# Each kept group of four gathers waits for the landing of the group before it

## The chip, the cores and the metric

One NeuronCore of a Trainium2 chip runs the whole program. The metric is the device time of one execution in microseconds (us). Engines are named as in the profile: PE (TensorE), DVE (VectorE), ACT (ScalarE), POOL (GpSimd), SP (SyncE); a "q" behind a name is the engine's sequencer, its instruction queue.

## What is computed

A stack of four graph layers over N = 6250 nodes with 128 features and E = 100000 edges that are sorted by destination. The change lies in the first one, which is two attention convolutions (GAT) in a row:

```
h = x @ W_node + b_node
for l in range(2):
    g = h @ W[l];  s = (g * a_src[l]).sum(-1);  d = (g * a_dst[l]).sum(-1)
    e = leaky_relu(s[src] + d[dst], 0.2)
    ex = exp(e - segment_max(e, dst)[dst]);  alpha = ex / segment_sum(ex, dst)[dst]
    h = segment_sum(g[src] * alpha[:, None], dst) + bias[l]
x = layernorm(x + h)
```

The three layers behind it (a GCN, a relational attention and a gated one) gather rows of nodes too, with functions of their own.

## The kernel before

**Groups.** The edges are cut into tiles of 128 and groups of GT = 4 tiles, 196 groups in all. For each edge the row of its source node (128 floats, 512 bytes) is needed. One indirect DMA, issued by POOL, gathers the 128 rows of one tile (64 KB), so a group takes four. Rows are needed only when the attention weights are known, yet their place is known from the start; so the kernel gathers them ahead of need. They land in `stash`, a ring of KEEP = 7 groups in SBUF, and SP stores each group from there to `edge_v` in HBM (256 KB), from where the sums reload it.

**Stages.** The program is a row of stages; each is a block in which the five engines run their own lists of instructions and which ends when all are done. Seven of them call `keep_gathers`, each with its own share of the 196 groups of a layer:

- preparing (L633 to L639): 24 groups; 12 others were gathered in the stage before by a function of its own (`gather_early`, L397)
- logits of layer 0 and 1 (`gat_logits`, L994): 79 and 76 groups. DVE, ACT and PE meanwhile loop over all 196 groups and make e; ACT loads the node numbers of each group (256 KB)
- softmax (`segment_softmax`, L1164): 11 and 10 groups
- sums (`gat_sums`, L1466): the last 70 and 110 groups. Meanwhile SP reloads all groups in order into `e_values`, DVE weights the rows (L1567) and makes one-hot matrices (L1568), PE adds them up per node (L1597). The loop has 208 visits, 12 more than there are groups, and a short chain on DVE and ACT finishes the stage.

Layer 0 gathers from the input x, layer 1 from `gat_tab`, which a stage between them writes.

**What sets the order of the gathers.** In `keep_gathers` POOL runs through its groups. Group j uses slot k = j % 7 of the ring. From the eighth group on it waits until the store that emptied the slot has landed (`s_st`). Then it increments `s_turn`, which nobody waits for here, and issues the four gathers; each adds 16 to `s_land[k]` as it lands, so a group adds 16 * GT = 64. Nothing else makes POOL wait.

**SP's queue.** In preparing, logits and softmax SP stores the groups in order (`keep_rows`, L271): it waits for 64 more on `s_land[k]` and issues the store at L269. In the preparing stage four short lists of stores of other tables stand behind it (L622 to L628). In the sums SP's list mixes reloads and stores:

```
for j in range(live):
    while c < min(3 * j + LOADED, first + j - 2):
        bring(c)
        c += 1
    keep_store(sp, first + j, j // KEEP, j % KEEP, k_land, k_st)
```

`bring(c)` (L1539) waits until DVE has used the buffer (LOADED = 4 of them), for groups of this stage also until the group's store has landed, and reloads group c. So SP reloads three groups for each kept one, until it has caught up with the gathers.

Of the kernel before, what the change touches and what calls it, by code (L numbers as in the profile page):

```python
# [37 lines left out]
GT = 4  # L38
# [14 lines left out]
KEEP = 7  # L53
# [35 lines left out]
def build(nc, A, out):  # L89
    top = ExitStack()  # L90
    with top:
# [161 lines left out]
        def gather_group(pool, rows, tab, edges, s_land):  # L253

            for t in range(GT):
                pool.indirect_dma_start(rows[:, t, :], None, tab[:, :], bass.IndirectOffsetOnAxis(ap=edges[:, t:t + 1], axis=0)).then_inc(s_land, 16)  # L256

        def keep_gathers(pool, tab, first, n, s_land, s_st):

            for j in range(n):  # L260
                r, k = j // KEEP, j % KEEP
                if r > 0:
                    pool.wait_ge(s_st[k], r * 16)
                pool.sem_inc(s_turn, 1)
                gather_group(pool, stash[:, k, :, :], tab, src_g[:, (first + j) * GT:(first + j + 1) * GT], s_land[k])

# [270 lines left out]
        with phase() as st:  # L537
# [68 lines left out]
            with nc.Block() as block:  # L606
# [25 lines left out]
                @block.gpsimd  # L632
                def _(pool):  # L633
                    g = nc.gpsimd
                    g.iota(tcol_i[:, :], pattern=[[1, TC]], base=0, channel_multiplier=TC).then_inc(s_io, 1)
                    g.iota(viota_i, pattern=[[1, VT]], base=0, channel_multiplier=0).then_inc(s_io, 1)
                    g.iota(vch_i[:, :], pattern=[[VR, RC]], base=0, channel_multiplier=1).then_inc(s_io, 1)
                    g.iota(pid_i[:, :], pattern=[[0, 2]], base=0, channel_multiplier=1).then_inc(s_io, 1)
                    keep_gathers(pool, A["x"], KEPT_FIRST, KEPT_PREP - KEPT_FIRST, k_land, k_st)  # L639
# [354 lines left out]
        def gat_logits(l):  # L994
# [5 lines left out]
            with phase() as st:  # L1000
# [27 lines left out]
                with nc.Block() as block:  # L1028
                    @block.gpsimd
                    def _(pool):  # L1030
                        nc.gpsimd.iota(pid_i[:, :], pattern=[[0, 1]], base=0, channel_multiplier=1).then_inc(s_pid, 1)
                        pool.wait_ge(s_pid, 1)
                        nc.gpsimd.tensor_copy(pid[:, :], pid_i[:, :]).then_inc(s_pid, 1)
                        pool.wait_ge(s_pid, 2)
                        keep_gathers(pool, gat_src(l), first, last - first, k_land, k_st)
# [128 lines left out]
        def segment_softmax(name, x, heads, last_max=None, aside=None, kept=None):  # L1164
# [12 lines left out]
            with phase() as st:  # L1177
# [31 lines left out]
                with nc.Block() as block:  # L1209
# [19 lines left out]
                    @block.gpsimd  # L1229
                    def _(pool):  # L1230
                        if aside is not None:
                            aside(pool, st)
                        if kept is not None:
                            keep_gathers(pool, kept[0], kept[1], kept[2] - kept[1], k_land, k_st)
# [1561 lines left out]
```

## Time and profile before

| | us |
|---|---|
| median of three runs | 6007.62 |
| lowest and highest of them | 6000.64, 6010.25 |
| the profiled execution's own time | 6002.55 |
| its span, from the first instruction to the last | 6000.7 |

| engine | busy us | share of the span |
|---|---|---|
| PE | 3534.7 | 59% |
| DVE | 3585.2 | 60% |
| ACT | 1535.2 | 26% |
| POOL | 4171.4 | 70% |

Most of POOL's busy time is gathers. The page counts 736 + 784 of them in the seven stages of the change, 48 early ones, and 2400 in the three later layers. A gather's time on POOL is the writing of its descriptors, not the transfer: that ends later, at the landing. Shares of the whole span say little here, since the stages differ: what counts is, in each stage, which engine ends last and what it waits for. The stages of the change lie between 91 and 2229 us of the span.

### The profile page before, as it was taken

What the parts mean: (1) busy time and instruction counts of PE and PEld (TensorE: products, weight loads), DVE (VectorE), ACT (ScalarE), POOL (GpSimd) and SP (SyncE); (2) the same over time, 40 slices, a digit from 0 to 9 for tenths busy, and PEclk for the clock granted to TensorE, in tenths of its full rate; (3) what the DMA queues carried; (4) which work ended last, traced back from release to release, by engine and by line L of the source; (5) the groups of instructions that cost most, each with busy time, mean ns of one, the idle gap of its engine ahead of it and who ended that gap; (6) DMA issues with size and microseconds to landing.
All of it is one profiled execution on the core that took longest, in us unless ns stands there. A gap on an engine that the chain in (4) does not pass through costs nothing. (4 is left out here: it accounts for less than half of the span.)

```text
span 6000.7 us, 104124 instructions
## 1 busy us (share of the span) xinstructions
PE 3534.7 (59%) x29332; PEld 2950.0 (49%) x29332; DVE 3585.2 (60%) x10985; ACT 1535.2 (26%) x3920; POOL 4171.4 (70%) x4416
## 2 busy tenths in 40 slices
PE   4666266566354443444554699999975862333446
PEld 2555255455354333344454477777754752333434
DVE  4499477699573234444454788888878952222335
ACT  0377001377100011000000555555540140000004
POOL 6677777377777746777776577777776457777772
PEclk8655599755596556666666899999997986666668
DMA  5588478488575544666672466666654722222221
GB/s 164 159 243 242 141 242 243 130 242 242 160 247 178 153 124 131 164 170 183 186 201 69 138 206 207 207 206 207 207 146 118 205 83 53 53 53 53 53 53 36
DMA packets 564730, 944.25 MB, mean 157 GB/s; under 512 B 122023, under 2 KB 226112, under 8 KB 563600
## 3 DMA queue, kind: packets, MB, share of 16 engines
q0 software_dynamic: 140576, 316.92, 21.2%
q1 hardware_dynamic: 263779, 403.40, 20.7%
q10 hardware_dynamic: 159840, 217.27, 12.2%
q8 instruction: 279, 4.57, 0.3%
q14 instruction: 256, 2.09, 0.1%
HBM read 703.64 MB, written 235.53 MB: 157 GB/s over the span
## 5 line engine op out<-in xcount | busy, mean ns | idle before, releaser
L256 POOL DMA_INDIRECT s_rows<-rel_tab,src_v x832 | 810.0, 974 | 270.2 <-issue 246.5
L256 POOL DMA_INDIRECT stash<-gat_tab,src_g x784 | 778.1, 993 | 251.7 <-issue 238.0
L256 POOL DMA_INDIRECT gcn_rows<-gcn_tab,src_g x784 | 751.0, 958 | 248.0 <-issue 236.9
L256 POOL DMA_INDIRECT ggn_rows<-ggn_tab,src_g x784 | 745.0, 950 | 248.2 <-issue 242.4
L256 POOL DMA_INDIRECT stash<-in_x,src_g x736 | 737.5, 1002 | 237.0 <-issue 223.3
L1597 PE MATMUL e_psb<-tmp,e_oh 128*128 x3328 | 540.5, 323 | 539.5 <-DVE e_oh L1568 461.6
L1597 PEld LDWEIGHTS e_psb<-tmp,e_oh 128*128 128x128 f32 x3328 | 484.2, 226 | 596.1 <-issue 596.0
L2117 PE MATMUL gcn_pso<-gcn_rows,gcn_oh 128*128 x1952 | 425.3, 391 | 523.8 <-SPq L965 511.3
L1944 PE MATMUL ggn_pso<-ggn_rows,ggn_oh 128*128 x1952 | 377.6, 375 | 586.7 <-SPq L965 575.2
L1160 PE MATMUL g_psc<-g_parts,g_oh 128*128 128x52 bf16 x9408 | 473.5, 221 | 314.7 <-DVE g_oh L1079 303.6
L1944 PEld LDWEIGHTS ggn_pso<-ggn_rows,ggn_oh 128*128 128x128 f32 x1952 | 356.2, 280 | 608.6 <-issue 606.1
L2117 PEld LDWEIGHTS gcn_pso<-gcn_rows,gcn_oh 128*128 128x128 f32 x1952 | 373.3, 286 | 539.8 <-issue 538.5
L1160 PEld LDWEIGHTS g_psc<-g_parts,g_oh 128*128 128x128 bf16 x9408 | 424.8, 120 | 364.0 <-DVE g_oh L1079 321.2
L1869 DVE TENSOR_TENSOR acc<-acc,ggn_pso 128x128 f32 x244 | 70.0, 287 | 714.7 <-PE ggn_pso L1944 711.1
L2057 DVE TENSOR_TENSOR acc<-acc,gcn_pso 128x128 f32 x244 | 69.7, 286 | 548.9 <-PE gcn_pso L2117 547.0
L1566 DVE COPY tmp<-gx 128x12 f32<-128x12 f32 x392 | 83.9, 214 | 449.3 <-DMA e_values<-edge_v 366.5
L1052 ACT ACTIVATE acc<-g_lo_rows,g_neg_pid 128x512 f32<-128x512 bf16 x392 | 283.0, 722 | 208.6 <-DVE g_oh L1079 197.7
L1568 DVE TENSOR_TENSOR e_oh<-iota,drel_v 128x512 f32<-128x512 f32 x416 | 285.2, 686 | 17.6 <-PE e_psb L1597 17.6
L2592 ACT ACTIVATE s_hm<-s_psr,tm_v 128x128 f32<-128x128 f32 x832 | 237.1, 368 | 172.9 <-PE s_psr L2527 172.9
L2049 DVE TENSOR_SCALAR gcn_oh<-iota,dst_tab,w_tab 128x128 f32<-128x128 f32 x976 | 275.6, 366 | 0.0
L1610 ACT ACTIVATE acc<-e_psb 128x128 f32<-128x128 f32 x98 | 27.2, 277 | 951.8 <-PE e_psb L1597 951.8
L1567 DVE TENSOR_TENSOR tmp<-e_values,gx 128x512 f32<-128x512 f32 x392 | 269.5, 688 | 0.0
(503 smaller groups left out, 8118.2 us busy)
## 6 DMA issues: line engine op xcount, KB each, us to landing
edge_v<-stash SPq DMA_DIRECT2D x392, 256.0 KB, 2.2
g_lo_rows<-lo_rows ACTq DMA_DIRECT2D x392, 256.0 KB
e_values<-edge_v SPq DMA_DIRECT2D x392, 256.0 KB, 3.9
oh_dram<-tmp ACTq DMA_DIRECT2D x208, 256.0 KB, 5.3
s_oh<-oh_dram SPq DMA_DIRECT2D x208, 256.0 KB
edge_v<-acc SPq DMA_DIRECT2D x208, 256.0 KB
r_values<-edge_v SPq DMA_DIRECT2D x208, 256.0 KB, 3.0
tmp<-drel_rows ACTq DMA_DIRECT2D x208, 128.0 KB, 5.3
```

The source lines that it names most:

```text
L256: pool.indirect_dma_start(rows[:, t, :], None, tab[:, :], bass.IndirectOffsetOnAxis(ap=edges[:, t:t + 1], axis=0)).then_inc(s_land, 16)
L1052: nc.scalar.activation(sq[:, k % 2, :], trow[:, k, GE:2 * GE], ACT.Square, bias=neg_pid[:, :]).then_inc(s_sq, 1)
L1160: m = nc.tensor.matmul(ps_c[k % 2][:, a * GT + t, 0:NBP], oh[:, k, a * GE + t * P:a * GE + (t + 1) * P], part[:, a, n, :], start=(n == 0), ...
L1566: v.tensor_copy(wv4[:, k, :, D:WCOLS], w.rearrange("p h t -> p t h"))
L1567: v.tensor_tensor(wv4[:, k, :, 0:D], vr[:, k % LOADED, :, :], w[:, 0, :].unsqueeze(2).to_broadcast([P, GT, D]), ALU.mult)
L1568: v.tensor_tensor(oh[:, k % RING, :, :], iota[:, :].unsqueeze(1).to_broadcast([P, GT, P]), drel_v[:, bass.ds(n * GT, GT)].unsqueeze(2).to_ ...
L1597: nc.tensor.matmul(ps_b[:, bass.ds(bank, 1), 0:WCOLS].rearrange("p o d -> p (o d)"), oh[:, k, t, :], wv[:, bass.ds(slot, 1), :].rearrange( ...
L1869: v_.tensor_tensor(ab, ab, ps_o[k % 2][:, 0:D], ALU.add).then_inc(s_acc, 1)
L1944: m = nc.tensor.matmul(ps_o[k % 2][:, 0:D], oh[:, k % 2, t, :], rows[:, bass.ds(slots[k], 1), t, :].rearrange("p o d -> p (o d)"), start=( ...
L2049: i = v.tensor_scalar(oh[:, k % 2, t, :], iota[:, :], dst_tab[:, col_], w_tab[:, col_], ALU.is_equal, ALU.mult)
L2117: m = mm(ps_o[k % 2][:, 0:D], oh[:, k % 2, t, :], rows[:, bass.ds(slots[k], 1), t, :].rearrange("p o d -> p (o d)"), start=(t == 0), stop= ...
L2592: m = f(hm[:, h, t, :], ps_r[h][:, t, D:2 * D], ACT.Copy, scale=tm_v[:, bass.ds(n * GT + t, 1)])
```

## The change

In `keep_gathers`, ahead of each group but the first of a call, POOL waits until `s_land` of the last group's slot has its full count, 64 for each time that the slot was used: all four gathers of the last group have landed. Only then come the increment of `s_turn` and the four gathers.

```diff
                 r, k = j // KEEP, j % KEEP
                 if r > 0:
                     pool.wait_ge(s_st[k], r * 16)
+                if j > 0:
+                    pool.wait_ge(s_land[(j - 1) % KEEP], ((j - 1) // KEEP + 1) * (16 * GT))
                 pool.sem_inc(s_turn, 1)
                 gather_group(pool, stash[:, k, :, :], tab, src_g[:, (first + j) * GT:(first + j + 1) * GT], s_land[k])
```

`gather_early` and the gathers of the later layers are as they were.

## Rows read from the trace of the kernel before

**Rows 1.** Busy us (instructions) by stretch: span, engines, granted clock, DMA share, GB/s

```profile
core 0: us, PE busy (x) PEld busy (x) DVE busy (x) ACT busy (x) POOL busy (x), PEclk, DMA share, GB/s
232.40:614.60 382.20, 236.44 (x4704) 212.12 (x4704) 378.84 (x992) 264.56 (x393) 290.13 (x301) 0.50 0.82 238
614.60:640.70 26.10, 0.00 (x0) 0.00 (x0) 0.00 (x0) 0.00 (x0) 16.86 (x18) 0.50 0.35 107
...
675.40:706.50 31.10, 0.00 (x0) 0.00 (x0) 0.05 (x1) 0.00 (x0) 20.57 (x22) 0.50 0.33 100
707.80:1083.40 375.60, 222.99 (x1536) 202.96 (x1536) 255.58 (x579) 27.92 (x134) 289.46 (x280) 0.90 0.77 232
1083.40:1122.70 39.30, 20.35 (x128) 18.62 (x128) 17.15 (x41) 4.75 (x23) 0.00 (x0) 0.80 0.15 31
...
2188.70:2228.30 39.60, 20.41 (x128) 18.68 (x128) 16.87 (x39) 4.75 (x23) 0.00 (x0) 0.76 0.17 37
```

**Rows 2.** Timeline, end of the preparing stage: start us, us, engine, line

```profile
207.49 0.86 ACT L749 ACTIVATE tm_v<-vt_psv 128x832 f32<-128x832 f32 x1 [8.91 <-PE vt_psv L648]
...
215.79 0.95 POOL L256 DMA_INDIRECT stash<-in_x,src_g  x1 [0.31 <-issue]
...
223.58 1.09 SPq L628 DMA_DIRECT2D dflat_v<-acc  x1
```

**Rows 3.** DVE's waits, 1000 to 1095 and 1830 to 2190: total us, times, longest

```profile
DVE tmp L1566 <- DMA e_values<-edge_v: 24.7, 6, 6.2
...
DVE tmp L1566 <- DMA e_values<-edge_v: 249.5, 66, 5.9
```

**Rows 4.** Gathers by stage: duration ns min/median/max, first and last start us

```profile
L256 POOL DMA_INDIRECT stash<-in_x,src_g x96: 940/944/1691, 92.6 to 215.8; - x96
...
L256 POOL DMA_INDIRECT stash<-in_x,src_g x316: 940/945/1377, 234.0 to 635.7; - x158
...
L256 POOL DMA_INDIRECT stash<-in_x,src_g x280: 940/974/1471, 708.9 to 1082.5; - x140
```

**Rows 5.** The gathers' landings, 160 to 217 and 708.5 to 1085 us

```profile
DMA to landing us min/median/max: 2.5/2.5/3.1
...
DMA to landing us min/median/max: 2.5/3.8/6.0
```

**Rows 6.** Timeline of POOL and of SP within the first logits

```profile
396.16 0.94 POOL L256 DMA_INDIRECT stash<-in_x,src_g  x1 [0.30 <-issue]
...
401.24 0.94 POOL L256 DMA_INDIRECT stash<-in_x,src_g  x1 [0.30 <-issue]
402.49 1.03 POOL L256 DMA_INDIRECT stash<-in_x,src_g  x1 [0.30 <-issue]
...
401.90 0.32 SPq L269 DMA_DIRECT2D edge_v<-stash  x1
...
405.67 0.32 SPq L269 DMA_DIRECT2D edge_v<-stash  x1
```

**Rows 7.** Releases of an idle POOL: semaphore instructions (ns, start), timeline

```profile
L401 POOLq EVENT_SEMAPHORE  x1: 10318/10318/10318, 48.7 to 48.7; - x1
...
59.77 0.94 POOL L256 DMA_INDIRECT stash<-in_x,p_early_edges  x1 [1.31 <-issue]
...
L401 POOLq EVENT_SEMAPHORE  x1: 17/17/17, 2.9 to 2.9; - x1
...
3.85 1.15 POOL L256 DMA_INDIRECT stash<-in_x,p_early_edges  x1 [2.02 <-DMA p_early_edges<-in_src]
...
43.47 0.17 DVE L444 CAST gvi<-gv 128x2 int32<-128x2 f32 x1
...
43.91 0.94 POOL L408 DMA_INDIRECT tmp<-edge_rows,gvi  x1 [15.18 <-DVE gvi L444]
```

## The prediction

> **What bounds the kernel now.** I read the stages first. The table of busy time by stretch [rows 1] is to be read for who is still at work at a stage's end: in the first logits stage DVE is busy for 378.84 of 382.20 us, then PE, DVE and ACT show nothing for 26.10 us while POOL is still at its gathers. The second half of the first softmax stage looks the same (DVE 0.05 us, POOL 20.57 us). In the preparing stage [rows 2] ACT's last work starts at 207.49 us, POOL's last gather at 215.79 us, and SP's stores, which its program puts behind the kept groups, follow at 223.58 us. So preparing, logits and softmax end with the gather stream, and the second layer's logits and softmax repeat this. The sums stages end with DVE and PE, some 39 us after POOL's last gather (39.30 and 39.60 us in [rows 1]), but that is a tail that hangs on the stream: the last groups must be stored, loaded, weighted and added, and then come twelve visits and the finish. DVE's waits [rows 3] say who sets the pace before that: 249.5 us for e_values, the reloaded gathers, in the last 360 us of the second sums stage. In the first one it is closer: 24.7 us in the last 95, and DVE is at work for 255.58 of 375.60 us [rows 1]. So I take the gather stream of 380 groups as the bound of all seven stages that `keep_gathers` runs in.
>
> Next, the pace of that stream. POOL writes descriptors for 0.94 us and is at the next gather 0.30 us later, without regard to what has landed: 315 steps from 234.0 to 635.7 us are 1.275 us each, 95 in the preparing stage 1.30 us, 279 in the first sums stage 1.34 us [rows 4]. In quiet stretches it is 1.25 us (the two starts 401.24 and 402.49 us in [rows 6] show it too).
>
> Last, what a landing takes. From a gather's start to its landing: 2.5 us where little else moves, median 3.8 and up to 6.0 us in the first sums stage [rows 5]. Within the logits the records of landings are incomplete, but SP's store of a group starts as soon as its four have landed. The group that ends with the gather at 401.24 us is stored at 405.67 us, which is 4.43 us; the one before (396.16, 401.90 us) took 5.74 us [rows 6]. DMA is busy 82% of that stage [rows 1]. **So at the moment POOL starts a new group, the last one has always 1.2 us or more to go**, and a wait for it blocks every time.
>
> **The change, part by part.** It removes nothing. It adds one wait per group but the first of each call: groups 24, 79, 11, 70 in the first layer and 76, 10, 110 in the second, less one each, 23 + 78 + 10 + 69 + 75 + 9 + 109 = **373 waits**. The twelve early groups have their own function and are not touched. The wait itself joins the semaphore instruction of POOL's sequencer that is there already, 17 ns [rows 7], on its queue and not on its engine: nothing for that.
>
> What a wait blocks: POOL's queue holds nothing but gathers in these stages, so behind it stand the next four, then all later ones. Who waits for those: SP's store of the group, and in the sums the reload and DVE. SP has its own queue and is not held longer by anything else.
>
> The price of one wait is *landing of the last gather, counted from its start* + *restart of POOL* − *the spacing that the next start had before*.
>
> Restart: three rows show POOL idle and then released [rows 7]. The semaphore instruction that began to wait at 48.7 us ended 10.318 us later, at 59.0, and the gather behind it began at 59.77: 0.75 us. The one at 2.9 us, on a landed load, was followed by a gather at 3.85: 0.92 us. Against these stands the gather that carries its wait itself: DVE's result at 43.47 + 0.17 = 43.64 us, start at 43.91, 0.27 us. The changed code has a semaphore increment between wait and gather, as the first two have, so I take **0.8 us**; bounds 0.27 and 0.92.
>
> Quiet stretches: 2.5 + 0.8 − 1.25 = **2.05 us** per group.
>
> Busy logits: the loop itself doesn't wait for gathers, so DVE keeps it at about 381 us (234 to 614.6), and its transfers go on beside the gathers so long. Nothing shows a landing there with the stream gated; the bounds are 2.5 us (quiet, rows 5) and 5.74 us, typically 4.4 and more [rows 6]. Gating takes the store of the last group away from the end of the next one, and thins gathers and stores; the loop's own loads stay. I take 4.0 us, nearer to the busy rows. A group then lasts 3 × 1.27 + 4.0 + 0.8 = 8.6 us, 381 / 8.6 = 44 groups fall into the loop in each layer, each dearer by 4.0 + 0.8 − 1.27 = 3.53 us: 88 × 3.53 = **311 us**.
>
> Busy sums: SP reloads three groups per kept group until it has caught up, by its formula min(3j + 4, first + j − 2): up to j = 60 in the first layer, 40 in the second. Landing 3.5 us (median before 3.8, bounds 2.5 and 6.0 [rows 5]): 100 × (3.5 + 0.8 − 1.34) = **296 us**. DVE doesn't become the bound: three groups per 8.3 us are fewer than it gets now, three per 5.4 us.
>
> The other 373 − 188 = 185 groups are quiet: 185 × 2.05 = **379 us**. Where this delay goes: in logits and softmax nothing else is left to hide it (the 26.10 us that DVE is early become some 250), in the preparing stage SP's stores move with it, in the sums the tail of 39 us moves as it is. The sum: 311 + 296 + 379 = **986 us**, made against the profiled execution's own 6002.55 us (span 6000.7), which lies 5 us under the median of the three runs, 6007.62. 6002.55 + 986 = 6989, so 6990.
>
> The Trainium skill (DMA: Bandwidth & Descriptors, Anatomy of one DMA) gives a gather path DMA about 2.0 us fixed plus its bytes at 436 GB/s, most of the fixed part being the receipt of the last write. For the 64 KB of a gather that is 2.15 us, an estimate from that page; the trace has 2.5 us in quiet stretches, so the measurement stands. By the page's figure every wait would cost 1.70 us and the time would be 6637 us.
>
> **The rivals.** *Thinned traffic.* The long landings may be made by the gathers and stores themselves, which come two fifths less often when gated (every 8.6 us instead of 5.1); then 2.5 us holds everywhere. For it: the 2.5 us return in the same stage kinds once the other traffic stops [rows 5]. Against it: the logits' loop keeps its own loads, and of the 238 GB/s of that stage [rows 1] gathers and stores are 2 × 256 KB per 5.1 us, 103 GB/s, less than half. 373 × 2.05 less the wider spacing before (88 × 0.02 + 100 × 0.09 = 11) = 754, so 6757 us; with a restart of 0.75, 6740. The Trainium skill (DMA: Bandwidth & Descriptors, Latency and other measured facts) says that HBM's access latency goes from 0.2 us to 2 us at high load and that a lighter load makes the fixed cost smaller, which speaks for this one; 2.5 against 4.4 to 5.7 us in the trace agrees in kind, but not in who makes the load.
>
> *Short restart.* If POOL restarts in 0.27 us as after DVE's result, each wait is 0.53 us cheaper: 986 − 198 = 788 on my landings, 6790 us, and 6560 us with quiet landings. Against: the two rows of the same form.
>
> *The sums hide it.* If DVE and PE, not the stream, bound the sums, their 296 + 78 × 2.05 = 456 us vanish: 6533 us. For it: DVE and PE end last there. Against: 249.5 us of waiting for e_values [rows 3].
>
> *Contention stays.* Landings of 4.9 us in the logits and 4.3 in the sums, restart 0.92: 80 × 4.55 + 100 × 3.88 + 193 × 2.17 = 1171, 7174 us.
>
> *Not slower.* The wait costs nothing if the four have landed by the time POOL would go on; the point is a landing within 1.25 us of the last gather's start, less restart. Then the time stays at 6003 us, and lower by whatever a thinner queue gives back to DVE's e_values waits before the streams meet. The shortest landing seen is twice that, and it would have to hold in all stages. That the wait tests the wrong thing, and is open from the start, comes to the same; against it, SP's stores use the same count and start only after the landing [rows 6].
>
> **How the numbers follow.** My forecast, 6820 to 7130 us around 6990: 0.60. Thinned traffic, 6700 to 6820: 0.16. Contention stays, up to 7180: 0.08. Short restart with quiet landings, 6540 to 6700: 0.08. The sums hide it, about 6530: 0.05. Not slower: 0.03, of which 0.01 is faster. The range takes in the first two whole and the lower part of the third, 6710 to 7150. Less than 0.2%, 12 us, is about what a measurement of this kernel can't tell from no change; slower by more has 0.97.
>
> **What would show it.** In the profile after, gathers in fours 1.25 to 1.34 us apart, then a gap of POOL put down to a DMA into stash, 373 times: 2.3 us with its usual 0.3 in quiet stretches, 3 to 4 in the busy logits. Groups 7.1 us apart at the softmax and the stages' ends, 8 to 9 in the loops. POOL alone for some 250 us at each logits stage's end, DVE waiting for e_values throughout the sums, and all stages after the second sums stage unchanged in length. A restart row of 0.3 us, or groups 7.1 us apart within the logits' loop, would show a term too large; sums stages of unchanged length would break the bound that I took.

## The result and the profile after

The changed kernel takes 6899.36 us (median of eight runs, 6882.9 to 6916.23), the kernel before 6003.17 us (5997.06 to 6010.25). The ratio is 1.1491, interval 1.1477 to 1.1505: 896 us slower. The profiled execution took 6897.5 us, its span is 6895.7.

First the page's costliest groups, for the gathers of the two layers: of the kernel before, and of the changed one. Columns: line, engine, operation and count | busy us, mean ns | idle us just ahead, and what ended most of it.

```profile
L256 POOL DMA_INDIRECT stash<-gat_tab,src_g x784 | 778.1, 993 | 251.7 <-issue 238.0
...
L256 POOL DMA_INDIRECT stash<-in_x,src_g x736 | 737.5, 1002 | 237.0 <-issue 223.3
```

```profile
L256 POOL DMA_INDIRECT stash<-gat_tab,src_g x784 | 767.4, 979 | 723.4 <-issue 656.3
L256 POOL DMA_INDIRECT stash<-in_x,src_g x736 | 725.1, 985 | 677.1 <-issue 591.2
```

The same 1520 gathers write their descriptors in a little less time (23 us), and POOL stands idle ahead of them for 912 us more (1400.5 against 488.7). 912 − 23 = 889 us, all but a few us of the difference: 912 / 373 waits = 2.44 us each. The profile puts most of that idle time down to "issue" and not, as the prediction had it, to a DMA. In e2 below, where the gather itself carries the wait, it names the DMA.

Busy time by stretch in the changed kernel: the first logits loop, what is left of its stage, the end of the first softmax, the first sums up to the last gather, its tail (the counterpart of [rows 1]).

```profile
core 0: us, PE busy (x) PEld busy (x) DVE busy (x) ACT busy (x) POOL busy (x), PEclk, DMA share, GB/s
284.10:660.40 376.30, 235.79 (x4704) 212.22 (x4704) 372.81 (x992) 264.62 (x393) 179.73 (x180) 0.50 0.70 200
660.40:910.60 250.20, 0.00 (x0) 0.00 (x0) 0.03 (x1) 0.00 (x0) 130.98 (x139) 0.50 0.24 73
...
945.40:997.00 51.60, 0.00 (x0) 0.00 (x0) 0.05 (x1) 0.00 (x0) 26.41 (x28) 0.50 0.24 76
998.30:1511.70 513.40, 320.98 (x1541) 286.13 (x1542) 256.49 (x582) 27.94 (x134) 273.92 (x280) 0.67 0.53 170
1511.70:1550.40 38.70, 18.94 (x125) 17.21 (x123) 15.78 (x38) 4.75 (x23) 0.00 (x0) 0.81 0.12 30
```

The loop takes 376 us where it took 382; then POOL alone needs 250 us where it needed 26. The softmax tail is 52 us for 31. The sums up to the last gather are 513 us for 376, and their tail is 39 us as before: it moved whole.

POOL and SP in the changed kernel, first within the logits loop, then behind it (start us, us, engine, line; in brackets the idle time ahead). SP's store starts when the group has landed.

```profile
452.04 0.94 POOL L256 DMA_INDIRECT stash<-in_x,src_g  x1 [0.30 <-issue]
456.86 1.10 POOL L256 DMA_INDIRECT stash<-in_x,src_g  x1 [3.88 <-issue]
...
705.00 0.94 POOL L256 DMA_INDIRECT stash<-in_x,src_g  x1 [0.30 <-issue]
708.34 0.94 POOL L256 DMA_INDIRECT stash<-in_x,src_g  x1 [2.40 <-issue]
...
456.09 0.32 SPq L271 DMA_DIRECT2D edge_v<-stash  x1
...
707.57 0.32 SPq L271 DMA_DIRECT2D edge_v<-stash  x1
```

In the loop: last gather at 452.04, landed by 456.09 (4.05 us), next gather at 456.86 (0.77 us). Behind it: 705.00, 707.57 (2.57 us), 708.34 (0.77 us). [rows 6] had the next gather 1.25 us after the last, and the landing after that.

DVE's waits in the whole first sums stage and in the last 477 us of the second. In the kernel before, the whole first sums stage had 53.6 us of the first kind; the second line is the counterpart of the 249.5 us in [rows 3]:

```profile
DVE tmp L1568 <- DMA e_values<-edge_v: 232.9, 67, 6.9
...
DVE tmp L1568 <- DMA e_values<-edge_v: 388.3, 66, 7.7
```

By stage, measured from one stage's end to the next, against the terms of the forecast:

| stage | before | after | more | forecast |
|---|---|---|---|---|
| preparing, 23 waits | 141.9 | 192.8 | 50.9 | 47 |
| logits, 78 and 75 | 410.0, 393.2 | 628.2, 608.3 | 433.3 | 444 |
| softmax, 10 and 9 | 65.8, 60.8 | 86.4, 79.2 | 39.0 | 39 |
| sums, 69 and 109 | 416.2, 616.6 | 553.3, 843.0 | 363.5 | 456 |
| together | | | 886.7 | 986 |

The spans differ by 895.0 us. The missing 8 are in the node stage ahead of the relational attention, 79.8 us in the profile of before and 88.7 in this one; e1 and e6 below, which take the time of before, have 87.9 and 88.0 there. In e6 the gathers are as in the kernel before, so this difference isn't the change.

### The profile page after: what moved, and what is told of

It reads as the page before. It is cut to its first block and busy times, and to the rows that moved or that the text cites. A ratio compares the mean times of both kernels' runs of the same rounds, so it can differ in the third digit from the quotient of the medians.

```text
span 6895.7 us, 104124 instructions
## 1 busy us (share of the span) xinstructions
PE 3699.7 (54%) x29332; PEld 3092.0 (45%) x29332; DVE 3571.0 (52%) x10985; ACT 1537.1 (22%) x3920; POOL 4147.2 (60%) x4416
## 3 DMA queue, kind: packets, MB, share of 16 engines
q14 instruction: 255, 2.09, 0.1%
## 5 line engine op out<-in xcount | busy, mean ns | idle before, releaser
L1599 PE MATMUL e_psb<-tmp,e_oh 128*128 x3328 | 700.8, 383 | 782.1 <-DVE e_oh L1570 714.3
L1599 PEld LDWEIGHTS e_psb<-tmp,e_oh 128*128 128x128 f32 x3328 | 621.4, 280 | 861.8 <-issue 861.3
```

Source lines behind the costliest of these rows:

```text
L1599: nc.tensor.matmul(ps_b[:, bass.ds(bank, 1), 0:WCOLS].rearrange("p o d -> p (o d)"), oh[:, k, t, :], wv[:, bass.ds(slot, 1), :].rearrange( ...
```

## The experiments

The theory after the result: a wait costs *landing of what it waits for + restart − the lead that this landing had*, on the path in all seven stages. The rivals are that blocking has a fixed price of its own, that the restart belongs to an idle POOL and not to the place of the wait, and, for the landings, which were shorter than forecast, that there is simply less traffic.

### e1: wait for the group before the last one

```diff
-                if j > 0:
-                    pool.wait_ge(s_land[(j - 1) % KEEP], ((j - 1) // KEEP + 1) * (16 * GT))
+                if j > 1:
+                    pool.wait_ge(s_land[(j - 2) % KEEP], ((j - 2) // KEEP + 1) * (16 * GT))
```

> Each group waits for the group before the last one instead of the last one. Theory (a wait costs landing + restart - the lead that the landing has): the lead grows by one group, 5.0 us, to 6.25 us from the last gather's start; landings of 2.5 to 5.7 us plus a restart of 0.78 fit into it but for a few in the logits' loops. So nearly all of the 896 us come back: 6003 to 6020 us. Rival (what costs is that POOL's queue can't run ahead of a wait, whatever it waits for): each of 366 waits still costs a restart less the usual 0.30 us, 0.48 x 366 = 176, so about 6180 us.

Measured: 6013.87 us, ratio to the kernel before 1.001 (1.000 to 1.0019). POOL's gathers on its page:

```profile
L256 POOL DMA_INDIRECT stash<-gat_tab,src_g x784 | 777.3, 991 | 257.5 <-issue 223.2
...
L256 POOL DMA_INDIRECT stash<-in_x,src_g x736 | 738.0, 1003 | 240.9 <-issue 194.0
```

The idle time is that of before within 10 us, with 366 waits in place. So neither the waiting instruction nor the tie between groups costs anything that can be measured; only a landing that comes after POOL's turn does. The rival's 6180 us is out.

### e2: the increment ahead of the wait

```diff
+                pool.sem_inc(s_turn, 1)
                 if j > 0:
                     pool.wait_ge(s_land[(j - 1) % KEEP], ((j - 1) // KEEP + 1) * (16 * GT))
-                pool.sem_inc(s_turn, 1)
```

> As the changed kernel, but the increment of s_turn stands ahead of the wait, so that the first gather of a group carries the wait itself. Theory (of the 0.78 us from landing to start, 0.5 us is the semaphore instruction that stands between): the start comes 0.27 us after the landing, as after DVE's result in the kernel before; quiet groups last 6.55 us instead of 7.08, 373 x 0.5 = 187 us come back: about 6710 us. Rival (an idle POOL needs 0.78 us for a first gather, wherever the wait stands): 6900 us, groups 7.08 us apart.

Measured: 6734.88 us, ratio 1.1218 (1.1199 to 1.1237), 164 us less than the changed kernel. POOL, and SP's store, in a quiet stretch:

```profile
706.68 0.94 POOL L256 DMA_INDIRECT stash<-in_x,src_g  x1 [0.30 <-issue]
709.46 0.95 POOL L256 DMA_INDIRECT stash<-in_x,src_g  x1 [1.83 <-DMA stash<-in_x,src_g]
...
709.22 0.32 SPq L271 DMA_DIRECT2D edge_v<-stash  x1
```

Landed at 709.22, 2.54 us after the last gather's start as before; the next one starts 0.24 us later, not 0.77. So half a microsecond of the restart comes with the semaphore instruction between wait and gather, and not with an idle POOL; the rival is out. The profile now names the DMA as the releaser. 164 us came back of the 187 expected; 158 of them lie in the seven stages of the change, 0.42 us per wait. Part of what is missing is that some landings came later: 4.0 us in the mean of the first logits loop where the changed kernel had 3.7 (not in the second loop), and 2.8 to 2.9 us for the last gathers of the sums where it had 2.7.

### e3 and e4: wait for the first three, or two, of the last group's gathers

The gathers that aren't awaited have semaphores of their own, and SP's store waits for both.

```diff
+                    pool.wait_ge(s_land[(j - 1) % KEEP], ((j - 1) // KEEP + 1) * (16 * HEAD))
...
+                    pool.indirect_dma_start(stash[:, k, t, :], None, tab[:, :], bass.IndirectOffsetOnAxis(ap=src_g[:, e:e + 1], axis=0)).then_inc((s_land if t < HEAD else s_land.more)[k], 16)
```

> As the changed kernel, but a group waits only for the first three gathers of the last one; the fourth has semaphores of its own, on which SP's store waits too. Theory: the awaited landing is that of a gather that started 1.25 to 1.34 us earlier, so each wait is cheaper by that: quiet 2.05 - 1.25 = 0.8 us, 284 x 0.8 = 227; in the logits' loops 89 x (3.7 + 0.78 - 2 x 1.27) = 173; together 400 us over the kernel before: 6400 us, 6350 to 6480. Rival (the cost is the restart and the drained queue, the same for every blocked wait): close to 6900 us.

> As the last one, with two gathers awaited and two on semaphores of their own. Theory: in quiet stretches the awaited landing lies before the time at which POOL would go on (2.5 + 0.78 - 3 x 1.25 < 0), nothing is lost; in the logits' loops 3.7 to 4.8 + 0.78 - 3 x 1.27 = 0.7 to 1.8 us for some 89 to 130 groups, in the busy sums at most 0.5 us for 100: 6060 to 6230 us, about 6110. Rival (blocking at all costs some 2 us): 373 times, about 6750 us.

Measured: with three 6571.68 us, ratio 1.0942 (1.0924 to 1.0960); with two 6361.14 us, ratio 1.0579 (1.0553 to 1.0605). So 566 and 355 us over the kernel before, where 400 and 100 to 110 were expected: the direction was right, but both times lie outside the ranges given. Timelines of quiet stretches, e3 then e4:

```profile
762.03 0.94 POOL L289 DMA_INDIRECT stash<-in_x,src_g  x1 [0.30 <-issue]
763.28 0.94 POOL L289 DMA_INDIRECT stash<-in_x,src_g  x1 [0.30 <-issue]
765.25 0.94 POOL L289 DMA_INDIRECT stash<-in_x,src_g  x1 [1.03 <-issue]
```

```profile
682.20 0.95 POOL L289 DMA_INDIRECT stash<-in_x,src_g  x1 [0.30 <-issue]
683.46 0.94 POOL L289 DMA_INDIRECT stash<-in_x,src_g  x1 [0.30 <-issue]
684.70 0.94 POOL L289 DMA_INDIRECT stash<-in_x,src_g  x1 [0.30 <-issue]
```

There the theory holds within 0.05 us: the third gather at 762.03, plus 2.5, plus 0.77 is 765.30, and the next group starts at 765.25, after an idle of 1.03 us instead of 2.40; with two awaited nothing blocks. The miss is in the busy stretches. Landings on record in the first sums stage, with four, three and two awaited:

```profile
DMA to landing us min/median/max: 2.4/3.3/4.5
```

```profile
DMA to landing us min/median/max: 2.4/3.7/5.5
```

```profile
DMA to landing us min/median/max: 2.5/4.0/5.2
```

These lines do not compare like with like: the last holds only the first two gathers of each group, and the place in the group counts. In the changed kernel the four gathers of a group take 3.8, 3.3, 2.9 and 2.7 us from first to last (means over the 70 groups of this stage): the first runs beside the store and the reloads, the last does not (rows at e7). So an earlier gather that is awaited lands later in any case. On top of that comes the looser gate: the second gather takes 3.3, 3.6 and 4.1 us with four, three and two awaited, the third 2.9 and 3.3 (means over 70, 60 and 60 groups; for two awaited no third is on record). The awaited landing in this stage is thus 2.7, 3.3 and 4.1 us. In the first logits loop it went from 3.7 to some 4.3 and 4.6 us (next group's start less 0.77 us, means over the loop); place and gate can't be told apart there. I had put the last gather's landing under the tight gate into the looser gates' sums. The rival with a fixed price per blocked wait (6900 and 6750 us) is out too, and clearly so in the quiet stretches.

### e5 and e6: the logits loop's own loads cut

ACT loads only 16 of the 1024 numbers of each group (the first four groups whole); e5 is the changed kernel with that, e6 the kernel before with that.

```diff
-                        def digits(g, k):
-                            act.dma_start(trow[:, k % RING, :], lo_rows[bass.ds(g, 1), :].to_broadcast([P, 2 * GE])).then_inc(s_lo[k % RING], 16)
+                        def digits(g, k, w=16):
+                            act.dma_start(trow[:, k % RING, 0:w], lo_rows[bass.ds(g, 1), 0:w].to_broadcast([P, w])).then_inc(s_lo[k % RING], 16)
```

> The changed kernel; in the logits ACT loads only the first 16 of 1024 node numbers of each group (the first four groups whole), so the loop's transfers fall from 256 KB to 4 KB a group; the numbers, and so the attention, are wrong, the instructions the same. Theory (the loop's own loads make the landing in the logits' loop 3.7 us instead of 2.5): landing 2.6 us, groups 7.1 instead of 8.5 us apart there, 89 x 1.4 = 125 us less: about 6775 us. Rival (gathers and stores of the groups themselves make it): landing stays at 3.7 us, the time at 6900.

> The kernel before with the same loads cut (same part of the computation wrong). Theory: landings in the logits fall from the 4.4 to 5.7 us of the kernel before to 2.5 to 3; the time hardly moves, as POOL's descriptors pace the stream: 155 groups x 0.08 us = 12 us less, about 5990 us. Rival (the ungated stream of gathers and stores makes its own landings long): landings stay above 4 us.

Measured: e5 6821.39 us, ratio to the kernel before 1.1354 (1.1335 to 1.1373), 78 us less than the changed kernel; e6 6008.39 us, ratio 1.0001 (0.9991 to 1.0010). POOL and SP within the logits loop, e5 and then e6:

```profile
444.12 1.02 POOL L256 DMA_INDIRECT stash<-in_x,src_g  x1 [0.30 <-issue]
447.56 1.40 POOL L256 DMA_INDIRECT stash<-in_x,src_g  x1 [2.42 <-issue]
...
446.80 0.32 SPq L271 DMA_DIRECT2D edge_v<-stash  x1
```

```profile
447.12 1.02 POOL L256 DMA_INDIRECT stash<-in_x,src_g  x1 [0.30 <-issue]
...
450.22 0.32 SPq L269 DMA_DIRECT2D edge_v<-stash  x1
```

e5: 2.68 us from the last gather to the landing, where the changed kernel took 4.05; e6: 3.10 us, where [rows 6] had 4.43 and 5.74. In the mean over the two loops, from the last gather's start to SP's store, it is 2.9 us for 3.7 and 3.8 when gated, and 3.0 for 4.9 and 4.8 when not. So the loop's own loads make most of what a landing takes over 2.5 us, gated or not; as the sole cause the rival (the gathers and stores do it) is out for the logits, and at most the last 0.4 to 0.5 us is left to it. Time came back less than expected, 78 us of 125: groups in the loop are 7.7 us apart, not 7.1, one half because the landing is 2.9 and not 2.6 us, the other because the gathers stayed some 1.35 us apart (the descriptors above took 1.02 and 1.40 us) and didn't go back to 1.25. In e6 the shorter landings bring nothing, since nobody waits for them; the 12 us that I expected from closer gathers didn't come either, so the loads aren't what spreads them.

### e7: the store runs beside the last gathers

SP waits also for the first two gathers of the next group before it stores a group. For this the first two and the last two gathers of a group have semaphores of their own, as in e4, and POOL waits for both pairs.

```diff
+            if late:
+                m = r * KEEP + k + 1
+                sp.wait_ge(s_land[m % KEEP], (m // KEEP + 1) * (16 * HEAD))
             sp.dma_start(edge_v[g * P:(g + 1) * P, :], stash[:, k, :, :].rearrange("p t d -> p (t d)")).then_inc(s_st[k], 16)
```

> As the changed kernel, but SP stores a group only when the first two gathers of the next one have landed too, so that the store, and the reloads behind it, run beside the last gathers of a group instead of its first ones; bytes and counts are the same. Theory (the gate brings store and reloads in step with the gathers: they start with the group and are done when the last gather lands, which is why the landing in the sums is 2.7 and not 3.8 us): landings in the sums rise to 3.3 or more, in quiet stretches to 2.8 or more; with 0.6 us for 179 groups of sums and 0.3 for 194 others some 160 us more: 6990 to 7130 us. Rival (the landings are short because there is less traffic per time): no change beyond 20 us, 6880 to 6920.

Measured: 7238.32 us, ratio to the kernel before 1.2051 (1.2028 to 1.2074): 339 us over the changed kernel with the same bytes and gates, twice what I expected (and outside the range given) and far from the rival's 20 us. POOL and SP over one group of the first sums stage, the changed kernel and then e7:

```profile
1103.74 0.94 POOL L256 DMA_INDIRECT stash<-in_x,src_g  x1 [2.35 <-issue]
...
1107.47 0.97 POOL L256 DMA_INDIRECT stash<-in_x,src_g  x1 [0.30 <-issue]
1110.78 0.94 POOL L256 DMA_INDIRECT stash<-in_x,src_g  x1 [2.33 <-issue]
...
1102.97 0.32 SPq L271 DMA_DIRECT2D edge_v<-stash  x1
1103.33 1.40 SPq L1546 DMA_DIRECT2D e_values<-edge_v  x3
1110.01 0.32 SPq L271 DMA_DIRECT2D edge_v<-stash  x1
```

```profile
1116.37 1.46 POOL L290 DMA_INDIRECT stash<-in_x,src_g  x1 [4.09 <-DMA stash<-in_x,src_g]
...
1120.66 0.94 POOL L290 DMA_INDIRECT stash<-in_x,src_g  x1 [0.31 <-issue]
1126.82 1.22 POOL L290 DMA_INDIRECT stash<-in_x,src_g  x1 [5.21 <-DMA stash<-in_x,src_g]
...
1120.70 0.32 SPq L301 DMA_DIRECT2D edge_v<-stash  x1
1121.07 3.44 SPq L1576 DMA_DIRECT2D e_values<-edge_v  x3
```

In the changed kernel SP issues the store at 1102.97 and three reloads from 1103.33, just ahead of the group's first gather; the last gather starts at 1107.47 and has landed by 1110.01, 2.54 us later. In e7 they are issued at 1120.70 and from 1121.07, right behind the start of the group's last gather at 1120.66, which lands 5.3 us later by its record. Busy time and DMA share over one group of the first sums stage, from its first gather's start to the last one's, and on to the landing; the changed kernel (three stretches up to the landing at 1110.0), then e7:

```profile
1103.74:1105.74 2.00, 1.16 (x8) 0.97 (x8) 0.00 (x0) 0.00 (x0) 1.70 (x2) 1.00 0.98 303
1105.74:1107.74 2.00, 0.00 (x0) 0.00 (x0) 1.51 (x5) 0.00 (x0) 1.39 (x3) 1.00 0.84 287
1107.74:1110.00 2.26, 1.16 (x8) 0.97 (x8) 2.26 (x5) 0.00 (x0) 0.71 (x1) 0.86 0.22 58
```

```profile
1116.37:1118.40 2.03, 2.03 (x10) 2.03 (x11) 2.03 (x6) 0.00 (x0) 1.73 (x2) 0.50 0.00 0
1118.40:1120.66 2.26, 1.84 (x9) 1.54 (x8) 0.50 (x1) 0.00 (x0) 1.66 (x2) 0.50 0.22 58
1120.66:1126.00 5.34, 1.90 (x8) 1.69 (x8) 0.15 (x2) 0.00 (x0) 0.94 (x1) 0.82 0.62 195
```

The last figures of each line are the DMA share and GB/s. In the changed kernel store and reloads start with the group (0.98, 0.84) and are over when the last gather moves (0.22). In e7 the DMA engines are idle at the group's start and busy just while the last gather is under way (0.62). POOL's gaps ahead of this group and the next are 4.09 and 5.21 us, where the changed kernel had 2.35 and 2.33. Over the whole stage the order is turned round: the four gathers of a group land after 2.9, 2.6, 2.7 and 4.1 us in the mean, where the changed kernel had 3.8, 3.3, 2.9 and 2.7. In quiet stretches, where the store alone moved, the last one takes 2.9 us instead of 2.5. The stages say the same: sums 118 and 147 us longer than in the changed kernel, logits 35 and 27. Not all of it is the landings: with a second wait ahead of each group the restart in e7 is 0.87 us in the mean instead of 0.78, some 35 of the 339 us. So the short landings of the gated sums come from this step between SP and the gathers; a smaller rate alone does not give them, since e7's rate is smaller still.

## Why the prediction was right, and where it was off

The measured 6899 us lies within the forecast of 6820 to 7130 and 91 us under its centre. That is not two large errors which cancel: by stage, all terms but the sums are within 11 us of what was measured.

**The bound was right.** The gather stream sets the end of all seven stages: the delay passed whole through logits and softmax, where POOL was last, and through the sums, where DVE and PE end last but on a tail of 39 us that only moved. The rival in which the sums hide it would have left their stages at 416 and 617 us; they took 553 and 843.

**The count and the sum were right in form.** 373 waits, each *landing + restart − spacing*: 2.57 + 0.77 − 1.25 = 2.09 us from the quiet rows against the 2.05 of the forecast. In quiet stretches e1, e3 and e4 changed the lead and e2 the restart, and each moved the price as the sum says.

**The restart was right:** 0.77 us for 0.8. e2 shows that the third row of [rows 7], 0.27 us, was no exception but the other form of the same wait. *Short restart* was excluded for the reason given, the increment between wait and gather.

**Busy logits:** I took 4.0 us for a landing and 44 groups in each loop; it was 3.7 and 3.8 us over 45 and 44 groups. The loop's own loads make most of it, as argued (e5). The two stages together came within 11 us, with 9 us in them that the forecast did not know (the late second gathers of the last section).

**Busy sums was the term that was mis-sized:** forecast 296 + 160 = 456 us for these stages, measured 363.5. I took 3.5 us for the landing that is awaited; it was 2.7 (2.54 at 1107.47 to 1110.01 in the group above). 100 × 0.8 = 80 of the 92 us too many; most of the rest is that gathers are 1.29 us apart there when gated, not 1.34. The reasoning that failed is the one that carried over a median of [rows 5], taken over all gathers of a stream without gaps, to the last gather of a group behind a gap. I had written for the logits that the gate takes the store away from the end of the next group, and did not see that in the sums the reloads hang on the same queue and go with it. e7 shows that step.

**Thinned traffic**, the strongest rival with 6757 us, came close in its number for the sums (2.5 us for 2.7) but not in its mechanism, and was wrong for the logits: the landings fell where the other traffic was put in step, and stayed long where the loop's own loads run on at their own pace. The Trainium skill (DMA: Bandwidth & Descriptors, Latency and other measured facts) says that a lighter load on HBM makes the fixed cost of a DMA smaller. This fits in kind: 2.5 us in quiet stretches, 3.7 beside the loop's loads, 2.9 without most of them. But by e7 what counts here is the load at the moment of the last gather, not the mean.

## What to carry to other kernels

Here a wait that closes a pipeline cost the awaited latency, plus the restart, less the lead it had, once per wait; one more group of lead made it free within the noise (1.001), and the same wait put directly on the DMA instruction, with no other semaphore work between, was 0.5 us cheaper. Take the latency for the sum from a transfer in the place it will have, and ask what the wait itself will put beside it. A stage that ends on another engine can still be paced by the stream: its tail just moves.

## What was not expected

In the changed kernel the second gather of a group starts late now and then, with POOL idle and nothing named:

```profile
708.34 0.94 POOL L256 DMA_INDIRECT stash<-in_x,src_g  x1 [2.40 <-issue]
711.07 0.94 POOL L256 DMA_INDIRECT stash<-in_x,src_g  x1 [1.79 <-issue]
```

The usual idle time there is 0.30 us. The timeline has 12 such gaps of 1.6 to 1.8 us in the seven stages, 17 us more than usual in all, and none in the kernel before. They follow the place in POOL's list and not the time: they stand in the 29th group of a call and in every 23rd from there (52nd, 75th, 98th), in both logits and both sums stages alike. e5 has them in the same groups, e3, e4 and e7 have them in the 29th and every 22nd from there. e2 has none, although POOL waits there as often; e1 and e6, where POOL waits rarely or not at all, have none over 1.2 us. So it looks as if they need a semaphore instruction that blocks ahead of the first gather, and not only an idle POOL. One reading is that POOL's sequencer has a delay of its own at these places of its list, which a lead over the engine hides; what the delay is wasn't tried.
